# One eight-core transformer chain on Trainium2: redundant semaphore waits left out, and the remaining waits reordered

### Which function is being tuned?

```python
def reference(x, ctx):                      # x (4, 512, 128), ctx (4, 77, 128), all f32
    # L0: pre-norm; self-attention, cross-attention, gated feed-forward (h * g * sigmoid(1.702 g))
    x = attention(ln(x), ln(x)) + x
    x = attention(ln(x), ctx) + x
    x = geglu_ff(ln(x)) + x
    # L1: post-norm; self-attention, cross-attention, relu feed-forward
    x = ln(x + mha(x, x)); x = ln(x + mha(x, ctx)); x = ln(x + ff(x))
    # L2: cross-attention, post-norm
    x = ln(x + attention(x, ctx))
    # L3: pre-norm; q, k, v and probabilities rounded to 8-bit integers; self, cross, gelu-gated ff
    x = attn_int8(ln(x), ln(x)) + x
    x = attn_int8(ln(x), ctx) + x
    return geglu(ln(x)) + x
```

### Which lines change?

Each engine's block now waits through an object `Waits`, which leaves a wait out if this engine has already waited for the same semaphore at that count or a higher one. The SyncE block is as before. Besides that, single waits are dropped where another one implies them: `spread` waits for the lowest part alone, the exponentials no longer wait for the reader of their probability slot, and `x_hi` waits for the last of its maxima. Where a step has several waits, the one that is expected to end last is put last, directly ahead of the instruction. No arithmetic, order of steps, bank or slot differs.

```diff
--- before.py
+++ after.py
@@ -856,6 +856,18 @@
             rows_free[p.turns.index(args)] = done
 
 
+class Waits:
+
+    def __init__(self, engine):
+        self.engine, self.reached = engine, {}
+
+    def wait_ge(self, semaphore, count):
+
+        if self.reached.get(semaphore, 0) < count:
+            self.engine.wait_ge(semaphore, count)
+            self.reached[semaphore] = count
+
+
 class Steps:
 
 
@@ -1072,7 +1084,8 @@
                     sp.wait_ge(*at(f"stored{u}", ()))
 
             @block.gpsimd
-            def _(pool):
+            def _(gpsimd):
+                pool = Waits(gpsimd)
                 nc.gpsimd.memset(mean_w[:, :], 1.0 / DM).then_inc(built, 1)
                 nc.gpsimd.memset(eps[:, :], EPS).then_inc(built, 1)
                 nc.gpsimd.memset(highest[:, :], MAGIC + 255.0).then_inc(built, 1)
@@ -1155,7 +1168,8 @@
                                                 ALU.add).then_inc(*mark("int_rounded", args))
 
             @block.tensor
-            def _(pe):
+            def _(tensor):
+                pe = Waits(tensor)
                 here = set()
 
                 def arrived(name):
@@ -1340,11 +1354,11 @@
 
                         a, s, c = args
                         norm, n = NORM_AFTER[a], plain_weight(a)[1]
+                        pe.wait_ge(*at("weight_centred", (a, n - 1)))
                         if a in FF_BIAS:
                             pe.wait_ge(*at("hidden_act", args))
                         else:
                             pe.wait_ge(*at("attn_out" if a in QUANT or direct(a, c) else "attn_out_pool", args))
-                        pe.wait_ge(*at("weight_centred", (a, n - 1)))
                         i = nc.tensor.matmul(half(("center", (norm, s))), centred_weight(a)[:, c, :],
                                              mine((HID if a in FF_BIAS else OS)[:, :, c, :], kind, args), start=False,
                                              stop=c == n - 1)
@@ -1380,8 +1394,7 @@
                         emptied((kind, args))
                         for b in range(GROUPS):
                             pe.wait_ge(*at(f"select_load{b}", ()))
-                        for part, name in enumerate(("hi", "mid", "lo")):
-                            pe.wait_ge(*at(f"{w}_{name}", (a, s)))
+                        pe.wait_ge(*at(f"{w}_lo", (a, s)))
                         for b in range(PAIR):
                             for part in range(PARTS):
                                 for c in range(HALVES):
@@ -1509,15 +1522,17 @@
                         i.then_inc(*mark("int_pv", args))
 
             @block.scalar
-            def _(act):
+            def _(scalar):
+                act = Waits(scalar)
                 nc.scalar.preload_act_table_set("natural_log_exp_and_others")
                 act.wait_ge(vectors_loaded, 16)
                 act.wait_ge(built, 4)
                 for kind, args in p.of("scalar"):
                     if kind == "square":
+                        if args[0] in CENTRED:
+                            act.wait_ge(*at("vectors_centred", ()))
                         act.wait_ge(*at("centered", args))
                         if args[0] in CENTRED:
-                            act.wait_ge(*at("vectors_centred", ()))
                             nc.scalar.activation(mine(SQ, kind, args), half(("center", args)), ACT.Square,
                                                  bias=centred_col(CENTRED[args[0]])).then_inc(*mark("squared", args))
                         else:
@@ -1577,8 +1592,6 @@
                         a, s, e, i = args
                         place = p.place["x_score_t", (a, s, i)][e]
                         act.wait_ge(*at("x_scored_t", (a, s, i)))
-                        if p.place_before["probs", args]:
-                            act.wait_ge(*at(*p.place_before["probs", args]))
                         nc.scalar.activation(P[0:CTX, p.place["probs", args], :].rearrange("p (b q) -> p b q", b=HALVES),
                                              banks[0:CTX, place:place + HALVES, :], ACT.Exp, scale=SCALE[a]).then_inc(
                             *mark("x_exp", args))
@@ -1586,15 +1599,13 @@
                         a = args[0]
                         place = p.place["score_t", args]
                         act.wait_ge(*at("scored_t", args))
-                        if p.place_before["probs", args]:
-                            act.wait_ge(*at(*p.place_before["probs", args]))
                         nc.scalar.activation(P[:, p.place["probs", args], :].rearrange("p (e q) -> p e q", e=PAIR),
                                              banks[:, place:place + PAIR, :], ACT.Exp, scale=SCALE[a]).then_inc(*mark("exp", args))
                     elif kind == "out_copy":
                         a, s, g = args
-                        act.wait_ge(*at(*pv_done(a, s, g)))
                         if a in AFTER_KEPT:
                             act.wait_ge(*at("projected", (AFTER_KEPT[a], s)))
+                        act.wait_ge(*at(*pv_done(a, s, g)))
                         nc.scalar.activation(OS[:, s, g, :], half(("pv_bank", args)), ACT.Copy).then_inc(
                             *mark("out_copied", args))
                     elif kind == "out_reciprocals":
@@ -1607,10 +1618,11 @@
                             *mark("out_reciprocals", args))
                     elif kind == "gate":
                         f, s, c = args
-                        act.wait_ge(*at("gate", args))
                         act.wait_ge(*at("projected", (LAST_KEPT[f], s)))
                         if f == "L0":
                             act.wait_ge(*at("gate_bias", ()))
+                        act.wait_ge(*at("gate", args))
+                        if f == "L0":
                             nc.scalar.activation(mine(HID[:, :, c, :], kind, args), half((kind, args)), ACT.Sigmoid, bias=gate_b[:, c:c + 1],
                                                  scale=1.702).then_inc(*mark("gate_act", args))
                         else:
@@ -1626,12 +1638,12 @@
                     elif kind == "int_exp":
                         a, u, n, e = args
                         m, h = unit(u, n), PAIR * n + e
-                        act.wait_ge(*at("int_bias", (a, u, n)))
                         if m >= PROB_SLOTS:
                             act.wait_ge(*at("probs_turned", (a, *divmod(m - PROB_SLOTS, HEADS // PAIR), e)))
                         elif e == 0:
                             for r in range(STREAMS):
                                 act.wait_ge(*at(*pv_done("L2c", r, GROUPS // PAIR - 1)))
+                        act.wait_ge(*at("int_bias", (a, u, n)))
                         nc.scalar.activation(P[:, m % PROB_SLOTS, SEQ * e:SEQ * e + SEQ],
                                              banks[:, p.place["int_score", args[:3]] + e, :], ACT.Exp,
                                              scale=quant(a, 4), bias=nbias[:, u, h:h + 1],
...
@@ -1666,7 +1678,8 @@
                                              ACT.Copy).then_inc(*mark("turned_cross", args))
 
             @block.vector
-            def _(dve):
+            def _(vector):
+                dve = Waits(vector)
                 def integers(dst, psum, factor, tmp, w, key):
 
                     nc.vector.tensor_scalar(tmp, psum, factor, MAGIC, ALU.mult, ALU.add).then_inc(
@@ -1696,11 +1709,12 @@
                     elif kind == "normalise":
                         n, s = args
                         gain, bias, to = LAYER_NORMS[n]
-                        dve.wait_ge(*at("rstd", args))
                         scaled = mine(H, kind, args)
                         if n in FOLDED_NORMS:
+                            dve.wait_ge(*at("centred_copy", args))
+                        dve.wait_ge(*at("rstd", args))
+                        if n in FOLDED_NORMS:
                             x = mine(X, kind, args)
-                            dve.wait_ge(*at("centred_copy", args))
                             nc.vector.scalar_tensor_tensor(x, scaled, col(gain), mine(RS, kind, args), ALU.mult,
                                                            ALU.mult).then_inc(*mark("norm_scaled", args))
                             dve.wait_ge(*at("norm_scaled", args))
@@ -1761,10 +1775,9 @@
                             start = GROUP * part
                             return x_cols[:, s, :, :].rearrange("p u (q r) -> p u q r", q=QUARTERS)[:, :, :, start:start + GROUP]
                         if kind == "x_hi":
-                            for e in range(GROUPS // HALVES):
-                                for u in range(TILES):
-                                    dve.wait_ge(*at("x_max", (a, s, e, u)))
                             dve.wait_ge(*at("x_columns_cleared", ()))
+                            dve.wait_ge(*max((at("x_max", (a, s, e, u)) for e in range(GROUPS // HALVES) for u in range(TILES)),
+                                             key=lambda done: done[1]))
```

(20 more changed lines are left out.)

### Where does the old version spend its time?

One profiled execution on the slowest core, in us unless ns is written; L12 is line 12 of the kernel. 1 busy time (PEld: TensorE's weight loads), 2 busy tenths in 40 slices (PEclk: granted clock), 3 DMA queues, 4 the chain that ended last, 5 costly groups with the idle time before them and its releaser, 6 DMA issues.

```text
span 303.6 us, 7618 instructions; the slowest of 8 cores (300.8 to 303.6 us)
## 1 busy us (share of the span) xinstructions
PE 277.4 (91%) x2778; PEld 172.7 (57%) x2778; DVE 226.6 (75%) x495; ACT 226.3 (75%) x424; POOL 65.0 (21%) x111
## 2 busy tenths in 40 slices
PE   8899999999999999999999989898998778979886
PEld 7766433444557775333343557474667455757676
DVE  3779999876566799899968463535548999998754
ACT  3759888978569779688996935655661899997785
POOL 8040101314003100000000600000000559674630
PEclk9979999999999999799999999999999999999999
DMA  6991000000000000000000000000000000000000
GB/s 122 232 299 65 0 3 2 2 0 2 2 2 1 1 2 2 0 2 2 2 0 3 1 2 2 1 2 0 2 0 2 1 2 0 3 2 2 1 2 18
DMA packets 3395, 6.03 MB, mean 20 GB/s; under 512 B 800, under 2 KB 2080, under 8 KB 3360
## 3 DMA queue, kind: packets, MB, share of 16 engines
q1 hardware_dynamic: 3360, 5.54, 6.8%
HBM read 5.41 MB, written 0.13 MB: 18 GB/s over the span
## 4 chain that ended last, share of the span: by engine, by line
PE 58%; DVE 27%; ACT 8%; issue 6%; POOL 0%; DVEq 0%; ACTq 0%; POOLq 0%
PE banks L1429 8%; DVE neg_max L1866 7%; DVE neg_max L1958 5%; PE banks L1316 5%; PE banks L1179 4%; PE banks L1416 4%; PE banks L1348 4%; PE banks L1375 4%; PE banks L1290 4%; PE banks L1307 3%; PE banks L1257 3%; PE banks L1211 3%; PE banks L1202 3%; DVE L0s_terms L1880 2%; PE banks L1389 2%
## 5 line engine op out<-in xcount | busy, mean ns | idle before, releaser
L1866 DVE TENSOR_REDUCE neg_max<-banks 128x2 f32<-128x1024 f32 x64 | 76.2, 1219 | 6.1 <-PE banks L1375 5.6
L1591 ACT ACTIVATE probs<-banks 128x1024 f32<-128x1024 f32 x64 | 63.0, 1022 | 8.9 <-PE banks L1416 8.4
L1179 PE MATMUL banks<-mean_weights 128*128 128x128 f32 x232 | 37.9, 294 | 2.6 <-POOL complement L1079 1.2
L1429 PE MATMUL banks<-probs,v_ones 128*32 128x256 f32 x512 | 38.0, 394 | 0.1
L1179 PEld LDWEIGHTS banks<-mean_weights 128*128 128x128 f32 x232 | 32.5, 200 | 8.9 <-issue 3.0
L1635 ACT ACTIVATE probs<-banks,neg_max_scaled,quant_scalars 128x512 f32<-128x512 f32 x32 | 24.7, 783 | 6.8 <-POOL neg_max_scaled L1147 6.6
L1582 ACT ACTIVATE probs<-banks 77x1024 f32<-77x1024 f32 x24 | 23.5, 1013 | 3.9 <-PE banks L1295 3.9
L1132 POOL TENSOR_TENSOR hidden<-hidden,out_sums 128x256 f32<-128x256 f32 x4 | 2.9, 729 | 96.9 <-ACT out_sums L1606 96.9
L1755 DVE TENSOR_REDUCE neg_max<-banks 128x8 f32<-128x616 f32 x24 | 18.2, 794 | 7.1 <-PE banks L1257 7.1
L1454 PE MATMUL banks<-identity,probs 128*128 128x128 f32 x128 | 19.0, 281 | 4.4 <-POOL probs L1154 2.3
L1154 POOL TENSOR_SCALAR probs<-probs,prob_reciprocals 128x512 f32<-128x512 f32 x32 | 21.8, 692 | 3.9 <-DVE prob_reciprocals L1966 3.8
(11 more groups left out here) (183 smaller groups left out, 578.3 us busy)
## 6 DMA issues: line engine op xcount, KB each, us to landing
weights<-weights_in SPq DMA_DIRECT2D x3, 512.0 KB, 11.6
weights<-weights_in SPq DMA_DIRECT2D x3, 256.0 KB, 8.8
weights<-weights_in SPq DMA_DIRECT2D x1, 704.0 KB, 8.3
weights<-weights_in SPq DMA_DIRECT2D x1, 448.0 KB, 9.6
weights<-weights_in SPq DMA_DIRECT2D x2, 192.0 KB, 7.6
term_rows<-term_rows_in SPq DMA_DIRECT2D x4, 96.0 KB, 4.3
weights<-weights_in SPq DMA_DIRECT2D x1, 320.0 KB, 10.7
x<-x_t SPq DMA_DIRECT2D x2, 128.0 KB, 2.8
```

What stands on the lines that cost most here:

```text
L1179: nc.tensor.matmul(banks[:, place, 0:128], mean_w[:, :], mean_w[:, :], start=True, stop=True)
L1429: i = nc.tensor.matmul(half(("pv_bank", (a, s, pair)))[VW * j:VW * j + VW, :], v_tile(a, kt)[:, GROUP * g + j, :], head_probs(args, j), st ...
L1591: nc.scalar.activation(P[:, p.place["probs", args], :].rearrange("p (e q) -> p e q", e=PAIR), banks[:, place:place + PAIR, :], ACT.Exp, sc ...
L1866: nc.vector.tensor_reduce(nmax[:, ATTENTIONS.index(a), s, u, h:h + PAIR], banks[:, place:place + PAIR, :], AX.X, ALU.max, negate=True).the ...
```

### What were the times without the change?

| | before |
|---|---|
| median of 3 runs | 304.69 us (304.53 to 304.92) |
| the profiled execution: its time, its span on the slowest core | 305.42 us, 303.6 us |
| spans of the 8 cores | 300.8 to 303.6 us |
| granted TensorE clock, core 0 | 0.989 |
| busy: TensorE, VectorE, ScalarE, GpSimd | 277.4, 226.6, 226.3, 65.0 us (91, 75, 75, 21%) |
| instructions in the span | 7618 |
| of these matmuls, weight loads, VectorE, ScalarE, GpSimd | 2778, 2778, 495, 424, 111 |

### What happened to the run time?

Slower: a run takes 0.66% more time than it did.

| | before | after |
|---|---|---|
| median of 5 runs | 304.92 us (304.53 to 305.55) | 307.01 us (306.56 to 307.59) |
| ratio | | 1.0066 (95%: 1.0044 to 1.0089) |
| profiled execution: time, span of the slowest core | 305.42 us, 303.6 us | 307.59 us, 305.7 us |
| instructions in the span | 7618 | 6848 |
| busy: TensorE, VectorE, ScalarE, GpSimd | 277.4, 226.6, 226.3, 65.0 us | 277.1, 226.8, 225.7, 65.3 us |

All times are medians that leave out executions in which the cores of one die show a clearly lower granted clock than the others (0.90 and 320.05 us once for the kernel before).

The account below looks back on a forecast made before the run. The prediction capped the gain at the 6% "issue" share, about 18 us of 303.6; ScalarE's 0.5 to 1.0 us and VectorE's at most 0.6 us gave 304.69 - 1.1 = 303.6 us, range 301.4 to 305.0 us.

Parts of the forecast that it names:

- The change can only shorten the handling of waits.: Whole kernel: the premise that the gain cannot exceed the 6% of "issue", about 18 us of 303.6.
- some 30 such handovers: VectorE, from a row maximum to the column copy with its two waits, 0.02 us: at most 0.6 us gained.
- cost at most 0.02 us there: TensorE at 63.23 us: score product's weight loads follow the transposed scores' by 0.02 us, with five waits between.
- the sequencer stepping through waits: After short products: if this makes up much of the 18 us, another 2 us could go, setting the low bound.
- The prediction's sum, 0.5 to 1.6 us: 5 to 10 exponentials on ScalarE, 0.5 to 1.0 us, plus VectorE's row-maximum handovers, at most 0.6 us.
- The strongest way to the other side: Earlier exponentials shift TensorE's phase; one more 1.23 us row maximum on the chain: about 305.8 us; slower by over 0.2%: 0.12.
- The ceiling of 18 us, the 6% of "issue": Chain that ended last: engines waiting for nothing the profile shows hold 6%, about 18 of 303.6 us, the most to gain.

### Why was the prediction wrong?

The prediction said 303.6 us, faster by 1.1 us. Measured were 307.01 us, 2.1 us slower than before. The change is the sum of three effects. The prediction saw only the first, and that one in the wrong place:

| effect | us | from | on cores at full clock |
|---|---|---|---|
| waits left out | -2.7 | leaving out alone: 301.64 us against 304.35 us | 297.7 - 300.8 = -3.1 |
| waits reordered, all but the gate's | +1.4 | change without the gate's reordering (303.00 us) less leaving out alone (301.64 us) | 299.6 - 297.7 = +1.9 |
| the gate's waits reordered | +3.5 | four jumps in the trace: 0.70 + 0.82 + 1.01 + 1.00 us | 303.0 - 299.6 = +3.4 |
| sum | +2.2 | measured: 307.01 - 304.92 = +2.1 | +2.2 |

The last column takes the span of the cores whose granted clock was 0.998 or more (medians), since the time of the slowest core also holds its stretches of lower clock. Its 303.0 us is from the comparison of the change itself, the others from the later ones.

With the gate's waits put back in their old order and everything else of the change kept, the kernel took 303.00 us against 304.35 us before (ratio 0.9960). With only those waits reordered in the kernel before it took 309.07 us (ratio 1.0149). The Trainium skill, "ScalarE: Activation LUTs", section "What ACT_TABLE_LOAD costs", gives about 1283 ns for a table load and about 1380 ns more for a drain at each switch of sets. The first figure agrees with the trace. The second does not show here: the gate activation starts at 294.08 us, right behind the load of 1.28 us that starts at 292.78 us.

**"The change can only shorten the handling of waits."** This step failed, and it is the one that gave the wrong sign. The sum had no term for the gate's reordered waits, which cost 3.5 us, and for the other reordered waits it had only a gain: some 30 such handovers, at most 0.6 us together. The copy behind a row maximum starts 0.103 us after it where it was 0.034 us: 0.07 us at each such place, on all eight cores alike. The largest single step, 0.45 us, is at a shuffle of VectorE that no longer starts together with its mask load. The Trainium skill, "Vector Engine (DVE) Microarchitecture Reference", section "Instruction fetch and dispatch", says that the sequencer issues an instruction's semaphore wait before it reads what kind of instruction it has. No run here shows that order; what the trace shows is that a semaphore instruction whose wait ends last puts 0.07 us of its own between the maximum and the copy.

**TensorE's five waits ahead of a score product "cost at most 0.02 us there".** As a reading of that place this is right, and the step from there to all of TensorE's waits failed. All five are made: two semaphore instructions hold four, and the fifth rides on the first weight load. TensorE's sequencer makes them early (core 0, kernel before, start in us):

```
62.286  semaphore instruction   two waits
62.477  semaphore instruction   two waits, until 62.965
63.105  weight loads of the transposed scores
63.231  weight loads of the score product   one wait
```

The semaphore instructions end 0.27 us before the loads of the score product. In the kernel after they are gone, and the loads follow those of the transposed scores by the same 0.02 us, so there they cost nothing. It is otherwise where the last input arrives with semaphore instructions still to come. Ahead of each of ten cross-attention score products three of them stand 0.11 us apart, and with TensorE's waits left out its stream comes forward by 2.2 us at the ten together. Leaving waits out on TensorE alone gave 302.50 us against 304.92 us, 2.4 us. The prediction had the mechanism ("the sequencer stepping through waits"), but only as an unlikely "another 2 us" at its low bound.

**The prediction's sum, 0.5 to 1.6 us from the handovers of ScalarE and VectorE.** With waits left out on ScalarE, VectorE and GpSimd alone the kernel took 304.46 us against 304.92 us (ratio 0.9988, 0.9975 to 1.0001): 0.5 us, at the low end and not clear of zero, and 0.2 us on the cores at full clock. A shorter handover does not have to lie on the path. With one wait in place of four ahead of the copies of the cross-attention maxima the gap fell from 0.23 to 0.04 us, and the time by only 0.2 us (ratio 0.9986, 0.9970 to 1.0003).

**"The strongest way to the other side": one more row maximum on the chain.** The direction came true and the reason did not, so that was luck (and 304.69 + 1.23 is 305.9 us, not the 305.8 us stated). The main loss is the same on all eight cores, sits in four gate stages, and goes away with one edit there. One smaller loss is a shift of this kind. Near 52 us TensorE falls back by 0.5 us on nearly every core in each kernel that leaves out TensorE's waits, and in none of the others. VectorE and GpSimd there, before and then after (core 3):

```profile
49.56 0.19 DVE L1896 CAST max_columns<-neg_max 128x8 bf16<-128x8 f32 x1
49.59 0.73 POOL L1132 TENSOR_TENSOR hidden<-hidden,out_sums 128x256 f32<-128x256 f32 x1 [19.41 <-ACT out_sums L1606]
```

```profile
49.32 0.73 POOL L1145 TENSOR_TENSOR hidden<-hidden,out_sums 128x256 f32<-128x256 f32 x1 [19.48 <-ACT out_sums L1617]
49.44 0.89 DVE L1909 CAST max_columns<-neg_max 128x8 bf16<-128x8 f32 x1
```

The column copy now starts behind GpSimd's operation and takes 0.89 us instead of 0.19 us. That the overlap is what stretches it is likely, but was not tried.

**The ceiling of 18 us, the 6% of "issue",** held as a bound on the gain but said nothing of the loss. A table load counts as busy time of ScalarE, and what held it back stands under the product that it waited for.

### What carries over to other kernels?

Leaving out waits is worth it on the engine whose semaphore instructions come after its last input (here TensorE: 580 of them, 2.4 us). Neither a count of `wait_ge` in the source nor one quiet place in the trace tells where they are exposed: at one product five waits cost nothing, at another three semaphore instructions cost over 0.3 us.

### What did the runs show of the hardware that was not expected?

- A semaphore instruction that is made after the last input is not free on TensorE or VectorE. In a row they are 0.11 us apart on TensorE and 0.10 us on VectorE (two of them and 0.23 us from the last maximum to its copy), and a single one ahead of VectorE's copy adds 0.07 us.
- One that is made before the last input costs nothing. In the kernel before, the copy starts 0.034 us after the end of VectorE's own earlier operation in all 128 cases, and in 57 of them a semaphore instruction stands between the two, made while that operation still ran.
- A kernel of 6848 instructions on eight cores repeats so well that the same delay appears on every core to 0.02 us. Differences of 0.07 us at one place could be read from one pair of profiles, while the times of whole runs are uncertain by about 0.7 us.
